# Two-layer graph attention on one core: order of the last products, banks of the turned sums, order of VectorE's work in the second pair of heads

**Profiler page.** The page is one execution under the profiler, slowest core; times in us unless marked ns, Lnnn a source line. Parts: engine busy times, 40 slices in busy tenths (PEclk is TensorE's granted clock), DMA queues, the critical chain, the costliest instruction groups (busy, mean ns, idle before and its releaser), DMA issues.

```text
span 1791.2 us, 34573 instructions
## 1 busy us (share of the span) xinstructions
PE 1667.4 (93%) x12528; PEld 1016.4 (57%) x12528; DVE 1315.1 (73%) x3130; ACT 1102.8 (62%) x2231; POOL 1033.5 (58%) x1287
## 2 busy tenths in 40 slices
PE   6899999999999999999999999999998999999885
PEld 4474655647465574655647456474655746556452
DVE  4678687786877768687786877768777786876756
ACT  3666565665666656566665666656566665656653
POOL 3456565664656656565565656656575565655645
PEclk9899999999999999999999999999999999999997
DMA  4000101001010010101001010010100101000000
GB/s 156 19 19 11 50 7 37 22 8 50 7 54 7 15 40 8 54 7 36 18 12 50 7 37 25 6 49 7 54 7 19 36 12 50 7 19 19 6 14 18
DMA packets 38248, 48.24 MB, mean 27 GB/s; under 512 B 2624, under 2 KB 38080, under 8 KB 38080
## 3 DMA queue, kind: packets, MB, share of 16 engines
q1 hardware_dynamic: 38080, 46.03, 8.0%
HBM read 33.44 MB, written 12.58 MB: 26 GB/s over the span
## 4 chain that ended last, share of the span: by engine, by line
PE 74%; DVE 12%; ACT 6%; issue 6%; POOL 1%; DMA 0%; DVEq 0%; SPq 0%; POOLq 0%
PE work L1106 19%; PE score L1106 16%; PE acc L1264 7%; PE acc L1196 6%; PE acc L1258 5%; PE score L1163 4%; PE work L1179 4%; ACT arena L575 4%; DVE sm L821 3%; PE work L1258 3%; PE score L1239 2%; DVE arena L866 2%; DVE arena L831 2%; PE acc L1217 2%; PE score L1121 2%
## 5 line engine op out<-in xcount | busy, mean ns | idle before, releaser
L866 DVE SCALAR_TENSOR_TENSOR arena<-score,uqT,adjT 128x512 f32<-128x512 f32 x576 | 389.2, 744 | 42.2 <-PE score L1239 31.7
L418 POOL TENSOR_SCALAR arena<-arena,rinv 128x512 f32<-128x512 f32 x384 | 282.2, 749 | 226.6 <-DVE rinv L827 226.6
L575 ACT ACTIVATE arena<-sm,nmax 128x512 f32<-128x512 f32 x384 | 273.5, 714 | 140.5 <-DVE nmax L821 138.7
L452 POOL TENSOR_TENSOR arena<-arena,adjT 128x512 f32<-128x512 f32 x192 | 223.9, 1166 | 130.8 <-ACT arena L616 121.8
L821 DVE CUSTOM_DVE_ANT_0 sm<-score,mask 128x512 f32<-128x512 f32 x384 | 247.6, 685 | 62.0 <-issue 30.2
L1196 PE MATMUL acc<-arena,v_tok 128*64 128x512 f32 x768 | 200.7, 614 | 11.2 <-DVE arena L831 9.6
L1179 PEld LDWEIGHTS work<-ident_f,arena 64*128 64x128 f32 x3072 | 113.8, 139 | 168.0 <-DVE arena L831 89.3
L425 POOL TENSOR_TENSOR rstd<-var,mhalf 128x1 f32<-128x1 f32 x128 | 68.7, 549 | 242.8 <-DVE var L785 242.8
L1264 PE MATMUL acc<-arena,u_den 128*3 128x512 f32 x1536 | 200.4, 592 | 0.0
L831 DVE COPY arena<-work 128x512 f32<-128x512 f32 x192 | 131.4, 684 | 82.2 <-PE work L1179 81.1
L613 ACT ACTIVATE arena<-score,nqT 128x512 f32<-128x512 f32 x192 | 130.2, 678 | 86.6 <-PE score L1239 59.0
(11 more groups left out here) (168 smaller groups left out, 3935.9 us busy)
## 6 DMA issues: line engine op xcount, KB each, us to landing
x_in<-in_x SPq DMA_DIRECT2D x16, 768.0 KB, 4.6
xb<-in_x SPq DMA_DIRECT2D x16, 768.0 KB, 4.7
out_x<-xres SPq DMA_DIRECT2D x64, 192.0 KB, 1.9
adj_u<-in_adj SPq DMA_DIRECT2D x16, 256.0 KB, 2.8
arena<-in_wk SPq DMA_DIRECT2D x1, 576.0 KB, 6.8
arena<-in_wq SPq DMA_DIRECT2D x1, 576.0 KB, 7.9
arena<-in_wv SPq DMA_DIRECT2D x1, 576.0 KB, 9.3
arena<-in_wf SPq DMA_DIRECT2D x1, 576.0 KB, 10.2
```

What stands on the lines that cost most here:

```text
L418: nc.gpsimd.tensor_scalar(pr, pr, rinv[:, p, t, i:i + 1], 1.0, ALU.mult, ALU.mult).then_inc(probs_ready, 1)
L452: nc.gpsimd.tensor_tensor(edge_at(n, HG - 1), t_ring[:, n % 2], adjT[:, n % TT], ALU.mult).then_inc(last_edge_ready, 1)
L575: nc.scalar.activation(probs[p % 2 * 2 + i][:, t], sm[:, n % NSM], ACT.Exp, scale=-1.0, bias=nmax[:, p, t, i:i + 1], accum_out=rsum[:, p, ...
L866: nc.vector.scalar_tensor_tensor(out=edge_at(n, j), in0=score[j][:], scalar=uqT[:, c, q:q + 1], in1=adjT[:, c], op0=ALU.max, op1=ALU.mult) ...
```

**Starting point.**

- time, median of 3: 1792.91 us (1792.54 to 1793.63)
- profiled execution: 1793.03 us, its span 1791.2 us
- PE busy: 1667.4 us, 93% of the span
- DVE busy: 1315.1 us, 73%
- ACT busy: 1102.8 us, 62%
- POOL busy: 1033.5 us, 58%
- chain that ended last: PE 74%, DVE 12%, ACT 6%, issue 6%, POOL 1%
- granted TensorE clock, mean: 0.991
- masked maximum, L821: x384, mean 685 ns
- exponential, L575: x384, mean 714 ns

**Reference program.**

```python
def L0(h, Wq, bq, Wk, bk, Wv, bv, Wf, bf, adj):      # 6 heads of 64
    q, k, v = heads(h @ Wq + bq), heads(h @ Wk + bk), heads(h @ Wv + bv)
    scores = einsum('bhqd,bhkd->bhqk', q, k) / sqrt(64)
    probs = softmax(scores + where(adj, 0.0, NEG)[:, None], axis=-1)
    return merge(einsum('bhqk,bhkd->bhqd', probs, v)) @ Wf + bf

def L1(h, adj, W, b, w_src, w_dst, H_w, H_b):         # 12 heads of 32
    f = einsum('bnd,ade->bane', h, W)
    attn = tanh(f) @ w_src + swap(tanh(f) @ w_dst)
    attn = softmax(where(adj, leaky(attn, 0.2), -999.0), axis=-1)
    o = elu(merge(einsum('banm,bame->bane', attn, f) + b))
    gate = sigmoid(h @ H_w.T + H_b)
    return gate * o + (1.0 - gate) * h

h = maximum(layernorm(x), 0.0);  x = x + L0(h, ...)   # x: (16, 512, 384)
h = maximum(layernorm(x), 0.0);  x = x + L1(h, ...)
return x
```

**Modification.** At the tail, TensorE does the value product of the fourth tile before the turn of the second tile's sums instead of after the third's, and VectorE takes the reciprocals of the fourth tile's softmax sums one tile of divisions earlier. The turned sums go to banks 0, 1, 4 and 5 in place of 0, 0, 1 and 1, so the last two go through score banks. In the attention, while the second pair's probabilities are turned, VectorE takes the maxima of the third pair before the low parts of the normalised input (turned_low), before the context's low part (ctx_low) and before the differences and positives of the graph before; the reciprocals move ahead too. No instruction is added or removed.

```diff
--- before.py
+++ after.py
@@ -49,7 +49,7 @@
     ("feat", 0): 5, ("feat", 1): 0, ("feat", 2): 2,
     ("gate", 0): 0, ("gate", 1): 1, ("gate", 2): 0, ("gate", 3): 1,
     ("tok", 0): 3, ("tok", 1): 4, ("tok", 2): 5, ("tok", 3): 2, ("uq", 0): 5,
-    ("num", 1): 0, ("fin", 0): 0, ("fin", 1): 0, ("fin", 2): 1, ("fin", 3): 1,
+    ("num", 1): 0, ("fin", 0): 0, ("fin", 1): 1, ("fin", 2): 4, ("fin", 3): 5,
     ("norm1", 0): 2, ("norm1", 1): 3, ("norm1", 2): 4, ("norm1", 3): 5,
 }
 for _t in range(TT):
@@ -92,7 +92,7 @@
              ("feat", 0), ("feat", 1), ("feat", 2), ("tok", 0), ("tok", 1), ("tok", 2), ("tok", 3),
              ("gate", 0), ("gate", 1), ("uq", 0), ("gate", 2), ("gate", 3), ("v", 0), ("q", 2), ("num", 1), ("v", 1)]
           + both("s", 0, 0) + both("s", 0, 1) + [("fin", 0)] + both("s", 0, 2) + [("v", 2)] + both("s", 0, 3)
-          + [("fin", 1), ("fin", 2), ("v", 3), ("fin", 3)] + both("s", 1, 0))
+          + [("v", 3), ("fin", 1), ("fin", 2), ("fin", 3)] + both("s", 1, 0))
 START_UP = ([("norm1", t) for t in range(TT)]
             + [("k", 0), ("q", 0), ("k", 1), ("q", 1), ("k", 2), ("q", 2), ("v", 0), ("v", 1), ("v", 2), ("v", 3)]
             + [x for t in range(TT) for x in both("s", 0, t)] + both("s", 1, 0))
@@ -912,31 +912,30 @@
                     positive(g - 1, 0)
                 pT_copy(g, 0, 3)
                 inverse(g, 1, 3)
+                maxima(g, 2, 0)
                 if fin:
                     difference(g - 1, 0)
                 if more:
                     turned_low(g + 1, 0, 0)
                     turned_low(g + 1, 0, 1)
-                maxima(g, 2, 0)
 
                 pT_copy(g, 1, 0)
+                inverse(g, 2, 0)
                 maxima(g, 2, 1)
-                inverse(g, 2, 0)
                 pT_copy(g, 1, 1)
+                inverse(g, 2, 1)
+                maxima(g, 2, 2)
                 ctx_low(g, 0)
-                maxima(g, 2, 2)
-                inverse(g, 2, 1)
                 pT_copy(g, 1, 2)
-                if fin:
-                    positive(g - 1, 1)
+                inverse(g, 2, 2)
                 maxima(g, 2, 3)
-                inverse(g, 2, 2)
                 if more:
                     turned_low(g + 1, 0, 2)
                     turned_low(g + 1, 0, 3)
                 pT_copy(g, 1, 3)
                 inverse(g, 2, 3)
                 if fin:
+                    positive(g - 1, 1)
                     positive(g - 1, 2)
                     difference(g - 1, 1)
 
@@ -1039,10 +1038,10 @@
                     inverse(b + 1, 0, 2)
                 inverse_den(b, 1)
                 divide(b, 1)
+                if more:
+                    inverse(b + 1, 0, 3)
                 inverse_den(b, 2)
                 divide(b, 2)
-                if more:
-                    inverse(b + 1, 0, 3)
                 inverse_den(b, 3)
                 divide(b, 3)
                 if more:
@@ -1357,10 +1356,9 @@
                     scores(b + 1, 0, 2)
                     values(b + 1, 2)
                     scores(b + 1, 0, 3)
+                    values(b + 1, 3)
                 turn_sums(b, 1)
                 turn_sums(b, 2)
-                if more:
-                    values(b + 1, 3)
                 turn_sums(b, 3)
                 if more:
                     scores(b + 1, 1, 0)
```

**Forecast.** TensorE, busy 93% of the span, was taken to bound the kernel; -1.2 us at the tail and -0.2 us in the second pair, -1.4 us x 15 = -21 us, gave 1772 us, range 1763 to 1784 us.

**Effect.** Change in run time: -1.3%.

The changed kernel took 1769.34 us (median, 1768.63 to 1770.28), the kernel before 1793.07 us measured beside it: a ratio of 0.9868, with a 95% interval of 0.9851 to 0.9885. That is 23.7 us or 1.3% less; the prediction had 1772 us and a range of 1763 to 1784 us.

The account below looks back on a forecast made before the run.

Parts of the forecast that it names:

- The main cause: Tail: the last value product, idle 1.71 us until VectorE divides the sums in work bank 0, finds its bank free.
- the tail's term: Gain at the tail between each two graphs, put at -1.2 us a graph.
- The limit set by GpSimd: First turn of probabilities after the tail: needs GpSimd's last scaling, which hardly moves; TensorE gets there about 1.0 us earlier.
- The step that failed: the second pair: VectorE's maxima first in the second pair's turns: waits of 0.96, 0.24 and 0.69 us change, net -0.2 us a graph.
- The second wait: Second pair, 0.24 us before: grows by about 0.5 us, as low parts come about 1.4 us later.
- the third wait: Second pair, 0.69 us before: about 0.2 us goes, since ScalarE's copy ends close behind VectorE's.
- 15 equal places: The gaps between each two graphs, each gaining 1.4 us, together -21 us.
- The stated way to a slower kernel: Delayed low parts add 0.6 us a graph, score-bank waits leave 0.3 us of tail's gain: about 1797 us; slower 0.04.

**Why the prediction was right, and where it was not.**

**The main cause, as predicted.** The kernel won because TensorE no longer waits at the end of each graph for a work bank of PSUM that VectorE has yet to empty. Before, the last value product of the next graph went into the bank that held the second tile's turned sums, and it waited for their division, 20.7 us over 15 tails; after, that wait is zero. Leaving the first and last graph out, a graph fell from 108.25 to 107.01 us. With only the tail's part of the change the kernel took 1771.3 us and a graph 106.98 us, so this part (the order of the products, the banks and the reciprocal) carries all of the steady gain. Its order and its banks each remove the wait: the new banks with the old order of products gave 1774.5 us (1.0 us a graph), the new order with the sums in work banks only 1779.4 us (0.65 us a graph), both together 1769.3 us. The Trainium skill's page "Perfetto Trace Analysis", section "Optimization Strategy", says that a gap repeating on the engine that should be saturated can mean that there isn't enough SBUF or PSUM for the next tile. The trace agrees that the repeating gap was a wait for PSUM, but not that there was too little of it: no bank had to be added, and with the old order of products the wait went when the table HOME named other banks for the sums.

**The size of the tail's term.** The prediction had 1.2 us a graph and the marks show 1.27 us. It started from a gap of 1.71 us, which was that of one disturbed graph; the usual gap was 1.36 us. The result was not hurt, since the term was taken from the second turn of probabilities, which the chain over VectorE's maxima and the exponentials was to bring 1.2 us earlier, and not from the gap.

**The limit set by GpSimd.** The prediction said that the first turn of probabilities would be held by GpSimd's last scaling, which hardly moves. That was seen: the scaling ends 8.96 us behind the first turned sums, before 8.93 us, and TensorE waits 0.21 us for it and is through with that turn about 1.3 us earlier, put down as 1.0 us. The reason given, that the scaling ahead holds it back, leaves out that this needs the early reciprocal: with the reciprocal ahead of that scaling put back to its old place TensorE waited 0.87 us for GpSimd, the kernel took 1774.9 us and a graph 0.32 us more. So the early reciprocal, to which the prediction gave no term, is part of the gain. The second turn of probabilities came at the same 11.63 us even so, which bears the prediction out that it is not the scaling that sets this turn.

**The step that failed: the second pair.** The prediction gave VectorE's new order in the second pair 0.2 us a graph. In the steady graphs it gives nothing (0.03 us lost), and with that order alone the kernel took 1792.2 us, no different from the 1793.0 us beside it. The mechanism was named: taking the maxima first shortens the wait for ScalarE's copy, but the low parts of the normalised input behind them keep the next scores from their banks. Those scores waited 0.58 us for the low parts, and the exponentials and ScalarE's copy behind them made a wait of 1.39 us where there had been 0.24 us. The second wait was put down as growing by as much as the first fell, 0.5 us; it grew by 1.15 us, which ate the third wait's 0.69 us too. With only the low parts (and one difference) put back ahead of the maxima that wait was 0.58 us, a graph took 0.39 us less and the kernel 1764.2 us, 5.2 us less than the change. So some 0.8 us of the growth comes with this move, and 0.35 us with the others.

**What the sum left out: both ends.** The prediction counted 15 equal places, 21 us. They gave 15 x 1.24 = 18.6 us. That the sum came within 3 us of the measured time is in part luck: its steady gain is 2.4 us too large, and it left out 5.8 us. This rest of the 24.4 us of span lies where the prediction did not look:

- the last tail, with no next graph: 2.7 us from the first turned sums to the end, since the turns no longer wait for the divisions;
- the last attention, which has no low parts of a next graph, so that the new order does pay: 1.2 us (the same attention ran 1.15 us faster with only VectorE's new order in it);
- the first graph: 1.5 us. Of this 1.05 us was there at the first turn of the second pair, ahead of which the change touches nothing in this graph, so it isn't the change's: over the eight kernels profiled, the first turn of probabilities of all came between 44.6 and 46.4 us. The other 0.44 us is VectorE's new order (0.43 us with it alone);
- the one disturbed graph: 0.36 us. There VectorE waits 1.41 us for the exponentials ahead of the fourth tile's maxima instead of 1.05 us, in the changed kernel too and in the same graph, but only the kernels with both the new order and the new banks lose nothing by it. What disturbs it no run shows.

The last tail is plain in the timelines of PE. Before, two waits of 0.92 us, and slower turns:

```profile
1772.78 0.85 PE L1277 MATMUL work<-ident_f,arena 128*128 128x128 f32 x3 [0.92 <-DVE arena L877]
...
1775.61 0.90 PE L1277 MATMUL work<-ident_f,arena 128*128 128x128 f32 x3 [0.92 <-DVE arena L877]
```

After, the turns in one row:

```profile
1750.00 0.49 PE L1276 MATMUL work<-ident_f,arena 128*128 128x128 f32 x3
...
1750.88 0.49 PE L1276 MATMUL score<-ident_f,arena 128*128 128x128 f32 x3
```

**The stated way to a slower kernel** asked that the new waits for the score banks eat most of the tail's gain. They cost nothing: in the changed kernel no turn of sums waits for a bank, because the fourth tile's maxima are done (in one graph at 1227.19 us) before the turns behind the value product begin (1227.29 us). With the old order of products the same banks did cost a wait of 0.39 us.

**What to carry to other kernels.**

Where the saturated engine shows the same gap in every round, ask which buffer the stalled product wants and when that buffer was last filled; giving it, or the result that holds it, a buffer that an earlier step has surely emptied can be worth more than reordering, and the two add up only in part (here 1.0 and 0.65 us, together 1.24 us). When a producer's work is moved ahead on a busy helper engine, follow what now stands behind it to the next product that needs a buffer from it: here a gain of 0.35 us at one turn cost 1.1 us at the next. Check a wait's size over all its repeats before it goes into a sum, and count the first and last rounds by themselves.

**What the runs showed of the hardware.**

In the last graph's second layer, where no work of a next graph fills the gaps, TensorE's granted clock fell from 2.4 to 1.2 GHz for a while in every kernel profiled, but not for the same time. The first row of each pair below covers eight microseconds of it, in which the engine was busy throughout: the mean clock was 0.68 with the tail's part of the change alone (all but VectorE's new order in the pair) and 0.83 in the changed kernel. The second row, two microseconds of these, shows the lower level in the one and the upper in the other. In the eight microseconds ahead the engine had been busy for 4.05 and 4.04 us. The columns are the stretch, its length, the busy time of PE, PEld, DVE, ACT and POOL, the granted clock, the DMA share and GB/s. With the tail's part alone:

```profile
1705.00:1713.00 8.00, 8.00 (x26) 6.35 (x25) 0.00 (x0) 2.35 (x4) 2.08 (x5) 0.68 0.00 0
1707.00:1709.00 2.00, 2.00 (x6) 1.63 (x5) 0.00 (x0) 0.48 (x1) 0.27 (x1) 0.50 0.00 0
```

In the changed kernel:

```profile
1704.00:1712.00 8.00, 8.00 (x31) 5.68 (x30) 0.00 (x0) 3.19 (x6) 1.94 (x4) 0.83 0.00 0
1707.00:1709.00 2.00, 2.00 (x10) 1.64 (x9) 0.00 (x0) 1.13 (x2) 0.00 (x0) 1.00 0.00 0
```

From the last turn of probabilities to the first turned sums of the last tail the first took 64.9 us and the second 63.8 us. Read in slices of one microsecond, the clock stayed at its lower level for about 6.8 us in the first and about 3.4 us in the second. The same short fall is in the kernel before (63.7 us), in the changed kernel with the old order of products and in the one with the reciprocal back in its old place (63.8 us each); the long one is in the changed kernel with the sums in work banks only (64.3 us), in the kernel before with VectorE's new order (64.6 us) and in the changed kernel with the low parts ahead of the maxima again (64.9 us). So the clock in this stretch has no share in the 24.4 us by which the changed kernel's span is shorter. But 1.1 us of the difference between the changed kernel and the one with the tail's part alone seems to come with the clock and not from the order of the work, and so do 0.9 us that the kernel before lost with VectorE's new order in that stretch. No run here shows why a kernel gets the one or the other, nor whether it does so each time: each was profiled once, and the mean clock of one and the same kernel, that with the tail's part alone, was 0.992 to 0.994 over its four executions.
